# The dst-score look-up of a graph kernel: three number parts summed in PSUM by 24 matmuls of 16 columns in place of 8 of 48

## The chip, the cores and the metric

The kernel runs on one core of a Trainium2 chip. The metric is the device time of one execution in microseconds (us); the figure of a kernel is the median of its runs. A profile is one execution taken by the hardware profiler, with its own time. PE is the TensorE matmul stream, PEld its weight loads, DVE the VectorE, ACT the ScalarE, POOL the GpSimd, SP the SyncE; a q behind a name (DVEq, SPq) is the engine's instruction sequencer.

## The reference

Four graph layers run one after the other on 12,500 nodes of 64 features and 200,000 edges sorted by destination; each ends in a residual sum and a layer norm. The change touches only the fourth, an attention layer with 8 relations:

```python
h = x @ Wr                     # for each relation r
s = h @ a_src
d = h @ a_dst
e = leaky_relu(s[src] + d[dst], 0.2)
e = where(mask, e, -inf)
w = exp(e - segment_max(e, dst)[dst])
alpha = w / segment_sum(w, dst)[dst]
out = out + segment_sum(alpha[:, None] * h[src], dst) + br
```

For every edge the kernel needs, of its own relation, two numbers of its destination node: `d[dst]`, and the score of the node's self loop.

## The kernel before, in words

Edges are padded to 200,704 and cut into G = 196 groups of 1,024 (128 partitions times S = 8 slots); a step handles one group t. Passes 0 to 2 (the first three layers) each gather the source rows of every group with eight indirect DMAs issued by POOL (L640), build one-hot matrices on DVE (L1370), and sum rows by destination on PE (L1028). Pass 3 is the fourth layer. The same gather (L640, 8 per group, from `rel_d`) fetches the transformed row of each edge and its source score. ACT copies that score out (L819) and stores the gathered group to memory (L817), from where SP loads it again LAG = 32 steps later, when its attention weights are known.

The order of the steps of pass 3 is written out by hand (`behind_the_gather`): 56 steps unrolled, a hardware loop over bodies of 28, and 28 + 32 more unrolled, the last 32 without a gather. Each engine goes through its own list in order. In step t DVE does, in `look_share_and_scan`:

- `add_sums` of group t-33 (L1704): it waits for PE's aggregation of that group and adds the PSUM sum to `sum_t`; then `shares` of group t-32 (L1692, L1694), both from t = 32 on;
- `look` of group t: the relation's one-hot `toh` (L1669), a wait for the group's dst row (SP) and for ACT's score copy, then for each window of 128 destination nodes that the group touches (one, for a few groups two): `oht`, the one-hot of destinations by edge (L1677); `meanwhile`, which builds the one-hot `oh` of group t-31 (L1370, two halves); a wait for PE; `sel`, PE's result times `toh` (L1681); a sum over the last axis into `sel2` (L1685); and the addition into `score` (L1687). Behind the windows it signals `s_drused`;
- one piece of the softmax of a chunk of 14 groups (L1711 to L1781, from t = 14 on), a different piece in each step of the 14.

PE does in step t: `look` (L1127): 8 matmuls, one per slot, of the 128 x 128 one-hot `oht` (loaded as weights) with the table of that node window; then `aggregate` of group t-32 (L1135, 8 fp32 matmuls, which the trace shows as 16 passes); then, in some steps, the transposes and sums of the softmax (L1141, L1163). The table `dtab3` holds each fp32 number as three bf16 parts, laid out for one window as (c, k, r): 2 kinds of number, 3 parts, 8 relations, 48 columns. So PSUM receives 8 x 48 columns, and the multiplication by `toh` and the sum over (k, r) on DVE pick the relation and add the three parts.

SP, in `feed`, issues in order for each step: the reload of a stored group (L512, waits for ACT's weighted rows), the next dst row (L504, waits for `s_drused`), and the indices of group t+4 (L533). POOL waits for these indices and for a free slot of four.

Of the kernel before, what the change touches and what calls it, by code (L numbers as in the profile page):

```python
# [4 lines left out]
N, E, D, R = 12500, 200000, 64, 8  # L5
P, S = 128, 8
# [40 lines left out]
def program(nc, x, src_p, dst_p, type_p, weight_p, dst_f, type_f, dst_c, dst_w, type_w, edge_attr, weights, out):  # L47
    f32, i32, i16, bf16 = mybir.dt.float32, mybir.dt.int32, mybir.dt.int16, mybir.dt.bfloat16
    ALU, ACT, AX = mybir.AluOpType, mybir.ActivationFunctionType, mybir.AxisListType
# [8 lines left out]
    with ExitStack() as ctx:  # L58
        sb = lambda n, s, d=f32: ctx.enter_context(nc.sbuf_tensor(n, s, d))
# [20 lines left out]
        dstf, edge_w, typef = [sb(n, [P, G + 1, S]) for n in ("dstf", "edge_w", "typef")]  # L80
        trip, trip_s = sb("trip", [128, T * 3]), sb("trip_s", [128, T * 3])
        drow, oht = sb("drow", [128, 2, GE], i16), sb("oht", [128, S * W], bf16)
        toh, sel, sel2 = sb("toh", [P, 2, S, R]), sb("sel", [P, S, 2, 3 * R]), sb("sel2", [P, S, 2])
        own_rel, own_group = sb("own_rel", [CR, 1]), sb("own_group", [CR, CH])
        rec = sb("rec", [P, S * CH])

# [30 lines left out]
        dtab3 = trip_s[:, :].bitcast(bf16).rearrange("p (w v c k r) -> p w v c k r", w=NW, v=2, c=2, k=3)  # L117
# [21 lines left out]
        oht_tile = oht[:, :].rearrange("n (p s) -> n p s", s=S)  # L139
# [12 lines left out]
        p_sum, p_tr = p_all[:, 0:2, :], p_all[:, 2:4, :]  # L152
# [90 lines left out]
        def wait_reg(eng, s, v):  # L243

            eng.wait_ge(s, v)
            eng.sem_inc(s_turn, 1)

        def wait_for(eng, s, v):

            if isinstance(v, int):  # L250
                eng.wait_ge(s, v)
            else:
                wait_reg(eng, s, v)
# [39 lines left out]
        def group_windows(eng, table, g):  # L293
            v = eng.value_load(win[0:1, table, bass.ds(g, 1)], min_val=0, max_val=(NW * G << 16) - 1)  # L294
            return eng.snap((v >> 7) & 511), eng.snap((v & 127) + 1), eng.snap(v >> 16)

        def within(v, most):
            return nc.s_assert_within(v, 0, most, skip_runtime_bounds_check_because=(
                "a group's last window holds its largest dst, which is below NP"))
# [37 lines left out]
        def of_group(buf, g):  # L337
            return buf[:, bass.ds(g, 1), :].rearrange("p a s -> p (a s)")

        def bc(ap, *shape):  # L340
            return ap.to_broadcast(list(shape))

        def by_tile(ap, width):
            return bc(ap.unsqueeze(2), P, S, width)

        def nodes(b, width=BC, at=0):
            return bass.ds(b * BC + at, width)
# [573 lines left out]
        def _(pe):  # L921
            pe.wait_ge(s_const, 2)
            pe.wait_ge(s_cols, 1)
            for c in range(6):
                for a in range(2):
                    at, bank = (c % 2) * G + a * SG, p_b[0:1, 0, :] if c > 3 else p_a[0:1, c // 2, :]
                    ins = nc.tensor.matmul(bank[:, at:at + SG], wcols[:, c, a:a + 1], ident[0:SG, 0:SG],
                                           start=True, stop=True)
            ins.then_inc(s_rows, 1)
            pe.wait_ge(s_wload, 16 * (len(WEIGHTS) + 3))  # L930
            for r in range(R):
                ins = nc.tensor.matmul(p_tr[0:D, 0, 2 * r:2 * r + 2], wt["wrt"][:, r * D:(r + 1) * D],
                                       wt["att"][:, 2 * r:2 * r + 2], start=True, stop=True)
# [185 lines left out]
            def look(t):  # L1119
                first, cnt, cum = group_windows(pe, 2, t)  # L1120
                with pe.Fori(0, cnt) as k:
                    wait_reg(pe, s_oh[3][0], cum + k + 1)
                    w = within(first + k * 2, 2 * NW - 1)
                    table = dtab3.rearrange("p w v c k r -> p (w v) (c k r)")[:, bass.ds(w, 1), :]
                    table = table.rearrange("p a e -> p (a e)")
                    for s in range(S):
                        ins = nc.tensor.matmul(p_sum[:, 0, s * 6 * R:(s + 1) * 6 * R], oht_tile[:, :, s], table,  # L1127
                                               start=True, stop=True)
                    ins.then_inc(s_agg[3], 1)

            def aggregate(a, u):
# [43 lines left out]
            def look_and_sum(it, i, lo):  # L1175
                t = it * BODY + i
                if lo < G:
                    look(pe.snap(t) if not isinstance(it, int) else t)
                if lo >= LAG:
                    aggregate(t - LAG, i % 2)  # L1180
                k, j = chunk_of(it, i)
                if j == 1 and 2 * CH <= lo < G + 2 * CH:
                    back_sums(k - 1)
                if CH <= lo < G + CH:
                    for at, piece in ((2, lay_scores), (4, lay_self), (12, back_exponents)):
                        if j == at:
                            piece(k)
# [3 lines left out]
            with pe.If(out_of_order(pe)):  # L1191
# [20 lines left out]
                with pe.Fori(0, NI) as it:  # L1212
                    for u in range(2):
# [6 lines left out]
                        for h, bank in ((0, p_a), (1, p_b)):  # L1220
                            nc.tensor.matmul(bank[0:D, u, 0:HB], wd65[:, :], stage[0:D + 1, u, h * HB:(h + 1) * HB],
                                             start=True, stop=False)
                            ins = nc.tensor.matmul(bank[0:D, u, 0:HB], wj66[:, :], sum_t[0:D + 2, nodes(b, HB, h * HB)],
                                                   start=False, stop=True)
# [4 lines left out]
                with pe.Fori(0, G) as g:  # L1229
                    look(g)  # L1230
# [24 lines left out]
        def _(dve):  # L1255
# [410 lines left out]
            def look(t, u, loaded, meanwhile):  # L1666

                first, cnt, cum = group_windows(dve, 2, t)
                ch(vec.tensor_tensor(toh[:, 0, :, :], by_tile(of_group(typef, t), R),  # L1669
                                     bc(rel_col[0:P, :].unsqueeze(1), P, S, R), ALU.is_equal))  # L1670
                wait_for(dve, s_drow[u], loaded)
                wait_for(dve, s_scan_copy, t + 1)
                with dve.Fori(0, cnt) as k:  # L1673
                    ch2 = Chain(dve, s_vch)
                    ch2.start()
                    w = dve.snap(within(first + k * 2, 2 * NW - 1))
                    vec.tensor_scalar(oht[:, :], drow[:, u, :], half_col[:, bass.ds(w, 1)], None,  # L1677
                                      ALU.is_equal).then_inc(s_oh[3][0], 1)
                    meanwhile()
                    wait_reg(dve, s_agg[3], cum + k + 1)  # L1680
                    ch2(vec.tensor_tensor(  # L1681
                        sel[:, :, :, :].rearrange("p s c (k r) -> p s (c k) r", k=3),
                        p_sum[0:P, 0, 0:S * 6 * R].rearrange("p (s c r) -> p s c r", s=S, c=6),
                        bc(toh[:, 0, :, :].unsqueeze(2), P, S, 6, R), ALU.mult))
                    ch2(vec.tensor_reduce(out=sel2[:, :, :], in_=sel[:, :, :, :], op=ALU.add, axis=AX.X))  # L1685
                    part = score[0:P, bass.ds(t + 1, 1), :, :].rearrange("p a c s -> p s (a c)")
                    ch2(vec.tensor_tensor(part, part, sel2[:, :, :], ALU.add))  # L1687
                dve.sem_inc(s_drused, 1)
                ch.start()
# [95 lines left out]
            def look_share_and_scan(it, i, lo):  # L1785
                t, u = it * BODY + i, i % 2
                a, lo_a = t - LAG, lo - LAG
                ch.start()
                if lo_a >= 1:
                    add_sums(a - 1, within(group_windows(dve, 0, a - 1)[0], (NP - 1) // FW))  # L1790
                if lo_a >= 0:
                    shares(a, u)
                ahead = lambda: None
                if 0 <= lo_a + 1 < G:
                    at = within(group_windows(dve, 0, a + 1)[0], (NP - 1) // FW)
                    ahead = lambda: one_hot(a + 1, 1 - u, at)
                if lo < G:
                    look(dve.snap(t) if not isinstance(it, int) else t, u, it * (8 * BODY) + 16 * (i // 2 + 1), ahead)
                else:
                    ahead()  # L1800
                k, j = chunk_of(it, i)
                if 2 * CH <= lo < G + 2 * CH:
                    for at_step, piece in ((0, own_sums), (2, weights)):
                        if j == at_step:
                            piece(k - 1)
                if CH <= lo < G + CH:
                    pieces = {1: (widen,), 3: (others,), 4: (own_scores,), 5: (own_self,), 6: (with_self,), 7: (breaks,),
                              8: (most_so_far,), 9: (most_of_all,), 10: (gaps,), 11: (factors,), 12: (sum_so_far,),
                              13: (sum_of_all,)}
                    for piece in pieces.get(j, ()):  # L1810
                        piece(k)
# [67 lines left out]
            with dve.If(out_of_order(dve)):  # L1879
# [69 lines left out]
                with dve.Fori(0, G // 2) as it:  # L1949
                    for u in range(2):  # L1950
                        ch.start()
                        look(dve.snap(it * 2 + u), u, it * 16 + 16, lambda: None)
# [122 lines left out]
```

## Time and profile before

| | us |
|---|---|
| median of 3 runs (8739.13 to 8746.04) | 8743.21 |
| time of the profiled execution | 8745.72 |
| its span | 8743.8 |
| POOL busy | 6089.7 |
| PE busy | 3651.0 |
| DVE busy | 3073.6 |
| ACT busy | 751.9 |

The span leaves out 1.9 us of start and end around it. A busy time is the sum of an engine's instructions over the span; idle time of an engine costs something only where the work that sets the end waits for it. In a row of the timeline, what stands in brackets is the idle time of the engine ahead of the row and what ended it; "issue" is time for which the profile shows no wait.

### The profile page before, as it was taken

Reading aid. Unit: us, or ns where it says so; the run is one execution under the profiler, and the core shown is the slowest. Engines: PE = TensorE matmul, PEld = TensorE weight load, DVE = VectorE, ACT = ScalarE, POOL = GpSimd, SP = SyncE. Lnnn points to the kernel's source line nnn. Section 1 sums busy time; section 2 is a strip of 40 time slices with the busy share of each in tenths; the row PEclk is TensorE's granted clock in tenths of the full one; section 3 lists DMA queues with packets and bytes.
Section 4 is the critical chain, followed back from the end, with each engine's and each line's share of the span. In section 5 each row is a group of like instructions: output and inputs, shape, how many; then the busy total and the mean of one; then the engine's idle time right before and its main releaser. Section 6 shows DMA issues by size and latency. Waiting matters only on the chain.

```text
span 8743.8 us, 85342 instructions
## 1 busy us (share of the span) xinstructions
PE 3651.0 (42%) x17786; PEld 3194.5 (37%) x17787; DVE 3073.6 (35%) x5808; ACT 751.9 (9%) x2319; POOL 6089.7 (70%) x6325
## 2 busy tenths in 40 slices
PE   3343433333434444343434343443314544545466
PEld 2333333333333333332333333332214444444454
DVE  4323233333222222222111111114336555555665
ACT  0000000000000000000000000001102222222230
POOL 6777777776777777776777777772477777767704
PEclk7656556566565665656665656655656656656675
DMA  2111111112222222221111111112544444444421
GB/s 55 30 30 30 30 31 29 31 30 50 54 58 56 56 56 56 57 55 29 28 29 28 29 29 28 29 28 62 171 94 119 119 111 111 115 104 116 122 59 24
DMA packets 573732, 520.89 MB, mean 60 GB/s; under 512 B 355547, under 2 KB 355547, under 8 KB 573344
## 3 DMA queue, kind: packets, MB, share of 16 engines
q0 software_dynamic: 200704, 212.34, 14.1%
q1 hardware_dynamic: 344256, 245.95, 10.4%
q10 hardware_dynamic: 28384, 58.61, 1.8%
q14 instruction: 290, 2.38, 0.1%
q8 instruction: 98, 1.61, 0.1%
HBM read 414.85 MB, written 100.74 MB: 59 GB/s over the span
## 4 chain that ended last, share of the span: by engine, by line
POOL 55%; issue 24%; DVE 11%; DVEq 5%; DMA 2%; PE 2%; POOLq 1%; ACT 0%; SPq 0%; ACTq 0%
POOL gat L640 54%; DVEq L294 2%; DVE oh L1370 2%; DMA rel_d<-sum_t 1%; DVE sel L1681 1%; DVE sel L1685 1%; PE p_b L1135 1%; POOL trip_s L667 1%; POOL trip L667 1%; DVE sum_t L1704 1%; DVE toh L1692 0%; DVEq L1673 0%; DVEq L1677 0%; DVE toh L1669 0%; DMA gat<-rel_d,idx 0%
## 5 line engine op out<-in xcount | busy, mean ns | idle before, releaser
L640 POOL DMA_INDIRECT gat<-x_d,idx x3136 | 2966.5, 946 | 1009.6 <-issue 1009.6
L1028 PE MATMUL p_all<-oh,msg 128*66 128x128 f32 (+1 forms) x6272 | 1405.2, 417 | 2382.4 <-DVE oh L1370 2382.4
L1028 PEld LDWEIGHTS p_all<-oh,msg 128*66 128x66 f32 (+1 forms) x6272 | 1273.7, 228 | 2521.5 <-issue 2157.3
L640 POOL DMA_INDIRECT gat<-rel_d,idx x1568 | 1535.0, 979 | 814.2 <-issue 732.1
L640 POOL DMA_INDIRECT gat<-in_x,idx x1568 | 1486.0, 948 | 495.7 <-issue 486.5
L1370 DVE SCALAR_TENSOR_TENSOR oh<-dstf,fine_col,p_b 128x512 f32<-128x512 f32 x1578 | 1107.4, 743 | 392.0 <-issue 363.4
L1028 PE MATMUL p_all<-oh,gat 128*64 128x128 f32 x3136 | 703.2, 417 | 1183.4 <-DMA gat<-x_d,idx 1151.2
L1028 PEld LDWEIGHTS p_all<-oh,gat 128*64 128x64 f32 x3136 | 636.5, 225 | 1259.2 <-issue 1061.7
L1135 PE MATMUL p_b<-oh,msg 128*72 128x128 f32 x3136 | 658.9, 398 | 76.6 <-DVE msg L1694 50.6
L1135 PEld LDWEIGHTS p_b<-oh,msg 128*72 128x72 f32 x3136 | 600.5, 225 | 93.4 <-issue 80.0
L1127 PE MATMUL p_all<-trip_s,oht 128*128 x1616 | 139.4, 237 | 1172.9 <-DVE oht L1677 1172.2
L1462 DVE TENSOR_TENSOR sum_t<-sum_t,p_all 64x128 f32 (+1 forms) x588 | 162.1, 276 | 1297.4 <-PE p_all L1028 1294.4
L1530 DVE TENSOR_TENSOR ea<-ea,gat 128x512 f32<-128x512 f32 x196 | 136.3, 695 | 1350.7 <-DMA gat<-x_d,idx 1350.7
L1127 PEld LDWEIGHTS p_all<-trip_s,oht 128*128 128x128 bf16 x1616 | 117.2, 166 | 1223.0 <-issue 1223.0
L830 ACT ACTIVATE msg<-ea,edge_w 128x64 f32<-128x64 f32 x1568 | 396.0, 334 | 1171.1 <-DMA ea<-he_d 1076.6
L1483 DVE COPY msg<-edge_w 128x8 f32 (+1 forms) x196 | 34.8, 177 | 1259.0 <-DMA gat<-in_x,idx 1258.6
L747 ACT ACTIVATE msg<-ea 128x512 f32<-128x512 f32 x196 | 123.3, 629 | 1821.7 <-DVE ea L1530 1821.7
L667 POOL TENSOR_TENSOR trip<-trip 128x1792 f32<-128x1792 f32 (+2 forms) x21 | 50.2, 2390 | 257.1 <-DVEq L1996 254.6
L1677 DVE TENSOR_SCALAR oht<-drow,half_col 128x1024 bf16<-128x1024 int16 x202 | 101.9, 505 | 262.4 <-DVE toh L1669 134.4
L760 ACT ACTIVATE work<-p_all 65x896 f32<-65x896 f32 x14 | 12.8, 914 | 1959.8 <-PE p_all L956 1959.8
L1681 DVE TENSOR_TENSOR sel<-p_all,toh 128x384 f32<-128x384 f32 x202 | 112.5, 557 | 66.1 <-PE p_all L1127 49.0
L1484 DVE TENSOR_TENSOR msg<-gat,edge_w 128x512 f32<-128x512 f32 x196 | 134.2, 685 | 0.0
(273 smaller groups left out, 3201.7 us busy)
## 6 DMA issues: line engine op xcount, KB each, us to landing
he_d<-gat ACTq DMA_DIRECT2D x196, 288.0 KB
ea<-he_d SPq DMA_DIRECT2D x196, 288.0 KB
ea<-in_edge_attr SPq DMA_DIRECT2D x196, 256.0 KB, 2.7
gat<-x_d,idx POOLq DMA_INDIRECT x3136
drow<-dst_d SPq DMA_DIRECT2D x196, 256.0 KB, 3.6
rel_d<-sum_t SPq DMA_DIRECT2D x14, 2016.0 KB, 7.1
gat<-in_x,idx POOLq DMA_INDIRECT x1568
gat<-rel_d,idx POOLq DMA_INDIRECT x1568
```

What stands on the lines that cost most here:

```text
L294: v = eng.value_load(win[0:1, table, bass.ds(g, 1)], min_val=0, max_val=(NW * G << 16) - 1)
L640: nc.gpsimd.indirect_dma_start(out=gat[:, q, s, 0:width], out_offset=None, in_=table, in_offset=bass.IndirectOffsetOnAxis(ap=idx[:, q, s:s ...
L667: nc.gpsimd.tensor_tensor(v[:, :, 0:width], v[:, :, 0:width], v[:, :, width:2 * width], ALU.add)\
L830: ins = nc.scalar.activation(msg[:, u, s, 0:D], hre[:, u, s, 0:D], ACT.Identity, scale=edge_w[:, bass.ds(a, 1), s])
L1028: ins = nc.tensor.matmul(p_sum[0:width, c % 2, 0:W], lhs(s), oh[:, c % 2, s, :], start=(s == 0), stop=(s == S - 1))
L1127: ins = nc.tensor.matmul(p_sum[:, 0, s * 6 * R:(s + 1) * 6 * R], oht_tile[:, :, s], table, start=True, stop=True)
L1135: ins = nc.tensor.matmul(p_b[0:HROW, 0, 0:W], msg[:, u, s, :], oh[:, u, s, :], start=(s == 0), stop=(s == S - 1))
L1370: return vec.scalar_tensor_tensor(out=oh[:, u, cut, :], in0=bc(dst.unsqueeze(2), P, S // 2, W), scalar=fine_col[0:P, bass.ds(at, 1)], in1= ...
L1462: return vec.tensor_tensor(part, part, p_sum[0:width, (c - 1) % 2, 0:W], ALU.add)
L1484: vec.tensor_tensor(msg[:, c % 2, :, 0:D], gat[:, q, :, 0:D], by_tile(w, D), ALU.mult)\
L1530: vec.tensor_tensor(ea[:, q, :, :], ea[:, q, :, :], gat[:, q, :, 0:D], ALU.add).then_inc(s_pre, 1)
L1681: ch2(vec.tensor_tensor(sel[:, :, :, :].rearrange("p s c (k r) -> p s (c k) r", k=3), p_sum[0:P, 0, 0:S * 6 * R].rearrange("p (s c r) -> p ...
```

## The change

PE multiplies each slot's one-hot with the three parts one after the other, 16 columns (2 kinds, 8 relations) each, and lets PSUM accumulate them; the whole output is 8 x 16 columns. Only the first matmul of a window sets `start`. DVE multiplies and sums 128 elements per partition in place of 384.

```diff
-        ... sel ... = ... sb("sel", [P, S, 2, 3 * R]) ...
+        ... sel ... = ... sb("sel", [P, S, 2, R]) ...
 # PE, look
-                    table = dtab3.rearrange("p w v c k r -> p (w v) (c k r)")[:, bass.ds(w, 1), :]
-                    table = table.rearrange("p a e -> p (a e)")
+                    table = dtab3.rearrange("p w v c k r -> p (w v) c k r")[:, bass.ds(w, 1), :, :, :]
+                    table = table.rearrange("p a c k r -> p (a c) k r")
                     for s in range(S):
-                        ins = nc.tensor.matmul(p_sum[:, 0, s * 6 * R:(s + 1) * 6 * R], oht_tile[:, :, s], table,
-                                               start=True, stop=True)
+                        for part in range(3):
+                            ins = nc.tensor.matmul(p_sum[:, 0, s * 2 * R:(s + 1) * 2 * R], oht_tile[:, :, s],
+                                                   table[:, :, part, :], start=(s == part == 0),
+                                                   stop=(s == S - 1 and part == 2))
                     ins.then_inc(s_agg[3], 1)
 # DVE, look
                     ch2(vec.tensor_tensor(
-                        sel[:, :, :, :].rearrange("p s c (k r) -> p s (c k) r", k=3),
-                        p_sum[0:P, 0, 0:S * 6 * R].rearrange("p (s c r) -> p s c r", s=S, c=6),
-                        bc(toh[:, 0, :, :].unsqueeze(2), P, S, 6, R), ALU.mult))
+                        sel[:, :, :, :], p_sum[0:P, 0, 0:S * 2 * R].rearrange("p (s c r) -> p s c r", s=S, c=2),
+                        bc(toh[:, 0, :, :].unsqueeze(2), P, S, 2, R), ALU.mult))
                     ch2(vec.tensor_reduce(out=sel2[:, :, :], in_=sel[:, :, :, :], op=ALU.add, axis=AX.X))
```

## Rows read from the trace of the kernel before

**Rows 1.** The page's chain that ended last, by engine, as shares of the span.
```profile
POOL 55%; issue 24%; DVE 11%; DVEq 5%; DMA 2%; PE 2%; POOLq 1%; ACT 0%; SPq 0%; ACTq 0%
```

**Rows 2.** L1677 (`oht`), 6221 to 6562 us: what its engine waited for (us, times).
```profile
  remote: 104.8, 26
```

**Rows 3.** The same line, 6562 to 8330 us.
```profile
  DVE toh L1669: 129.3, 146
  ACT trip L819: 17.3, 18
```

**Rows 4.** L1681, 6562 to 8330 us: ns min/median/max, first and last start.
```profile
L1681 DVE TENSOR_TENSOR sel<-p_all,toh x169: 548/558/559, 6564.5 to 8329.5; 128x384 f32<-128x384 f32 x169
```

**Rows 5.** POOL's groups, 6562 to 8310 us: count | busy us, mean ns | idle us before.
```profile
L640 POOL DMA_INDIRECT gat<-rel_d,idx x1301 | 1276.6, 981 | 471.9 <-issue 390.4 <-DMA idx<-key_d 81.5
```

**Rows 6.** Timeline of one step, from 7092.9 us: start, duration, engine, instructions.
```profile
7092.93 0.48 DVE L1677 TENSOR_SCALAR oht<-drow,half_col 128x1024 bf16<-128x1024 int16 x1 [0.99 <-DVE toh L1669]
7093.33 1.40 DVE L1370 SCALAR_TENSOR_TENSOR oh<-dstf,fine_col,p_b 128x512 f32<-128x512 f32 x2
7093.98 0.58 PEld L1127 LDWEIGHTS p_all<-trip_s,oht 128*128 128x128 bf16 x8 [5.82 <-issue]
7093.98 0.70 PE L1127 MATMUL p_all<-trip_s,oht 128*128 x8 [5.44 <-DVE oht L1677]
...
7094.83 0.56 DVE L1681 TENSOR_TENSOR sel<-p_all,toh 128x384 f32<-128x384 f32 x1
...
7094.88 3.66 PE L1135 MATMUL p_b<-oh,msg 128*72 128x128 f32 x16 [0.20 <-issue]
7095.42 0.55 DVE L1685 TENSOR_REDUCE sel<-sel 128x16 f32<-128x384 f32 x1
...
7100.72 0.28 DVE L1704 TENSOR_TENSOR sum_t<-sum_t,p_b 72x128 f32 x1 [1.14 <-issue]
```

**Rows 7.** L1127 over the whole span: durations of one, ns min/median/max.
```profile
L1127 PEld LDWEIGHTS p_all<-trip_s,oht x1616: 140/168/283, 6252.3 to 8329.0; 128*128 128x128 bf16 x180
L1127 PE MATMUL p_all<-trip_s,oht x1616: 198/236/261, 6252.3 to 8329.1; 128*128 x180
```

**Rows 8.** Timeline at 8084 us, a look behind transposes: PE, then PEld.
```profile
8084.29 0.63 PE L1127 MATMUL p_all<-trip_s,oht 128*128 x8
...
8084.20 0.61 PEld L1127 LDWEIGHTS p_all<-trip_s,oht 128*128 128x128 bf16 x8
```

**Rows 9.** Stretches: us, busy of PE, PEld, DVE, ACT, POOL, then granted clock.
```profile
7299.96:7301.43 1.47, 1.47 (x18) 1.47 (x16) 0.62 (x3) 0.00 (x0) 1.17 (x2) 1.00 0.81 223
8084.20:8084.92 0.72, 0.72 (x13) 0.72 (x13) 0.72 (x2) 0.45 (x1) 0.63 (x1) 1.00 0.99 221
7093.98:7094.68 0.70, 0.70 (x8) 0.58 (x8) 0.70 (x2) 0.32 (x2) 0.39 (x2) 0.50 0.90 346
```

**Rows 10.** Timeline at 7300 us: weight loads of 112 columns (their matmuls have 8).
```profile
7299.96 1.47 PEld L1141 LDWEIGHTS p_a<-ident,xs 128*112 128x112 f32 x14
```

**Rows 11.** DVE's groups by shape, 6562 to 8330 us: count | busy us, mean ns.
```profile
L1681 DVE TENSOR_TENSOR sel<-p_all,toh 128x384 f32<-128x384 f32 x169 | 94.2, 557 | 19.9 <-PE p_all L1127 4.4 <-issue 0.2
L1685 DVE TENSOR_REDUCE sel<-sel 128x16 f32<-128x384 f32 x168 | 92.9, 553 | 5.8
...
L1704 DVE TENSOR_TENSOR sum_t<-sum_t,p_b 72x128 f32 x163 | 46.1, 283 | 174.9 <-issue 114.7 <-PE p_b L1135 27.5 <-DVE dtab L1748 4.2
...
L1692 DVE TENSOR_TENSOR toh<-typef,rel_col 128x64 f32<-128x64 f32 x163 | 36.8, 226 | 17.8
```

**Rows 12.** DVE's groups by shape, 8490 to 8743 us: a reduce of 448.
```profile
L2005 DVE TENSOR_REDUCE r<-work 128x7 f32<-128x448 f32 x14 | 8.5, 609 | 0.0
```

**Rows 13.** Timeline of a step with a short piece: PE, then DVE.
```profile
7495.28 3.66 PE L1135 MATMUL p_b<-oh,msg 128*72 128x128 f32 x16 [0.36 <-issue]
...
7499.46 0.28 DVE L1704 TENSOR_TENSOR sum_t<-sum_t,p_b 72x128 f32 x1 [1.14 <-PE p_b L1135]
```

**Rows 14.** Timeline of DVE in a step whose look follows softmax transposes.
```profile
7152.80 0.56 DVE L1681 TENSOR_TENSOR sel<-p_all,toh 128x384 f32<-128x384 f32 x1 [0.48 <-PE p_all L1127]
```

More of the change, by code:

```diff
@@ L82, in program @@
         drow, oht = sb("drow", [128, 2, GE], i16), sb("oht", [128, S * W], bf16)
-        toh, sel, sel2 = sb("toh", [P, 2, S, R]), sb("sel", [P, S, 2, 3 * R]), sb("sel2", [P, S, 2])
+        toh, sel, sel2 = sb("toh", [P, 2, S, R]), sb("sel", [P, S, 2, R]), sb("sel2", [P, S, 2])
         own_rel, own_group = sb("own_rel", [CR, 1]), sb("own_group", [CR, CH])
```

## The prediction

> **What bounds the kernel now.** I read the chain that ended last first: over the whole span it is mostly POOL [rows 1], which issues the gathers of all four passes. The change touches only the look-up of pass 3, so the question is who sets the pace there. For that I asked what the vector engine waits for ahead of `oht` (L1677), the first work of a look. Before 6562 us, steps 0 to 31, it waited 26 times for a remote event, 104.8 us in all [rows 2], about 4 us a time. What it needs there is the gathered group, so POOL paces these steps. From 6562 us on that wait is gone: of 169 windows 146 began behind the engine's own `toh`, and 18 behind ACT's score copy with less than 1 us each [rows 3]. Now POOL waits instead: 81.5 us for `idx` [rows 5], which SP issues in each step behind the dst row that waits for DVE's `s_drused`. The rates agree. POOL alone needs (1276.6 + 390.4)/1301 x 8 = 10.25 us for the 8 gathers of a group [rows 5]; the looks follow each other in 1765/163 = 10.8 us [rows 4]. So from t = 32 to 195, 164 groups with 169 windows [rows 4], DVE's chain sets the time; what lengthens a step lengthens the kernel. The 32 steps after the last gather have no look and don't change.
>
> Next, what within a look sets the start of `sel` (L1681) [rows 6]. `oh` ends at 7094.73, PE's look at 7094.68, `sel` starts at 7094.83. Both are done just before it: PE has no slack left. Where PE's look began late, behind transposes, DVE stood 0.48 us ahead of `sel` [rows 14]. PE's added time goes into the step one for one.
>
> **The change, part by part.**
>
> *PE's look.* 8 pairs of weight load and matmul become 24; each matmul instruction in the trace has its own load, 1616 of each [rows 7], and I take that to hold for three matmuls with the same weights too. What does a pair cost? The 8 loads took 0.58 us and one takes 168 ns, so (0.58 - 0.168)/7 = 59 ns from one to the next; the matmuls (0.70 - 0.236)/7 = 66 ns [rows 6, 7], at a granted clock of 0.50 [rows 9], the 1.2 GHz level. The telling row is a look that ran at clock 1.00 [rows 9], 2.4 GHz: matmuls (0.63 - 0.198)/7 = 62 ns, loads (0.61 - 0.168)/7 = 63 ns [rows 7, 8]. Had the columns set the price, it would have halved. It didn't, so something that doesn't follow the clock sets it, and a third of the columns should not make a pair cheaper. Mean of the four: 62.5 ns. The new look lasts 23 x 62.5 + 198 = 1.64 us, against 0.70: +0.94 us. Bounds: 23 x 59 + 198 = 1.56 (+0.86) and 23 x 66 + 236 = 1.75 (+1.05).
>
> The Trainium skill (TensorE: Matmul & The Clock Gate, section Back-to-back issue gap) gives matmuls of 1 to 64 columns a floor of about 25 ns, or about 62 ns where its sequencer's firmware decodes each. By an estimate from the first figure 24 matmuls would take some 0.6 us and the look would not grow; by the second it grows as above, and the look at clock 1.00 speaks for the second.
>
> *DVE behind it.* `sel` falls from 384 to 128 elements per partition. The nearest row is `add_sums` with 128 elements and PSUM as an input, 283 ns; a line through 64 elements at 226 ns and 384 at 557 ns gives 292 [rows 11]. I take 288: 0.27 us saved. The reduce falls from 384 to 128 elements, still 16 sums: 553 ns less 256 x 1.03 (the slope of that line) is 289; by the slope to the reduce of 448 elements in 609 ns [rows 12], 0.875, it would be 329. The first is nearer, since the other reduce has 7 sums: 0.26 us saved. Together 0.53 (0.49 to 0.54).
>
> *Sum for a step.* +0.94 - 0.53 = +0.41 us until `s_drused`, x 169 = +69 us (0.32 x 169 = 54 to 0.56 x 169 = 95). SP's dst row, indices and reload all follow `s_drused` and shift by the same 0.41; behind them POOL has the slack of the 81.5 us and ACT's weighting keeps its distance to PE.
>
> *Wait that comes next.* `aggregate` stands behind the look on PE and ends 0.94 later, while DVE comes to `add_sums` only 0.41 later: 0.53 us of its slack are used up. In one step aggregation ended 2.2 us ahead of `add_sums` [rows 6], in another only 0.5 [rows 13], both with the same 1.14 us of idle time. 27.5 us of that idle time ended on PE [rows 11], at 1.14 each in 24 steps; if each of these now waits 0.53 more, 13 us. A look behind transposes [rows 14], at most one in each of 12 chunks, can lose 0.53 too, 6 us. Zero to 19, I take 10.
>
> *Steps 0 to 31.* The 33 windows before 6562 gain 0.41 us each, covered by 4 us of waiting for the gather [rows 2]; without that cover they would cost 14 us. The larger program, 32 more PE instructions per look, I cost at nothing: PE has idle time ahead of most looks, 5.44 us in one step [rows 6].
>
> Sum: +69 + 10 = +79 us. The profiled execution took 8745.72 us, 2.5 above the median of the runs; on the median, 8743 + 79 = **8822 us**. The bounds together are +54 and +114.
>
> **The rivals.**
>
> *A pair gets cheaper with its columns: faster.* If 16 columns cost a third of 48, 24 pairs take the old 0.70 us and DVE keeps its 0.53 us: 169 x 0.53 = 90 us, of which POOL at 10.25 us per group lets through about 75: 8668 us. It decides from the point where the look grows by less than 0.53: (0.70 + 0.53 - 0.20)/23 = 45 ns per pair. For it: nothing in the trace has 16 columns or repeats its weights, so loads could be cheaper there. Against it: the look at clock 1.00.
>
> *No change.* A pair at 41 to 49 ns, or POOL covering more than I think: it paces pass 3 at 10.25 against 10.8 us, a margin of 5%. About 8743 us.
>
> *A pair gets dearer: much slower.* The rows nearest in columns are L1141's, 8 columns wide: 14 loads in 1.47 us [rows 10], 105 ns each, at clock 1.00 [rows 9]. 24 of them take 2.5 us, +1.8 - 0.53 = 1.3 us x 169 = 215, and waits: 8968 us. Three matmuls in a row into the same PSUM columns would work the same way if each waited for the last. Against it: those are fp32 loads, a form the look doesn't have, and L1135 adds 16 passes into the same columns in 3.66 us, at 229 ns each no more than its longer passes explain.
>
> **How the numbers follow.** The forecast has 0.80, faster 0.07, no change 0.05, much slower 0.08. By itself the forecast spans 8797 to 8857. A measurement of this kernel can tell about 0.2%, 17 us, from no change, and all of that span lies above it: slower 0.88, same 0.05, faster 0.07. For 8 in 10 I widen it by about 20 us on either side, for the fixed part of DVE's two instructions and for how well the waits are covered: 8780 to 8880. The other cases, 0.2 together, stay outside.
>
> **What would show it.** In the profile after: PE's L1127 with 4848 matmuls, a look of 1.6 to 1.7 us where it was 0.7; `sel` waiting for PE in nearly all of 202 windows, some 0.9 us each; `sel` and the reduce near 0.29 us; looks 11.2 to 11.3 us apart; POOL's wait for `idx` up from 81.5 to about 150 us; passes 0 to 2 and the last 32 steps unchanged. It would be wrong if the look stayed under 1.2 us, if DVE's `oht` waited for the gather again, or if `add_sums` waited over 0.5 us in most steps.

## The result: 1.1% slower, and the profile after

The changed kernel took 8837.4 us (median of 6 runs, 8831.67 to 8845.13), the kernel before 8743.44 us beside it (6 runs, 8739.13 to 8746.04). The ratio is 1.0108, with a 95% interval of 1.0095 to 1.0121: +94 us, where the forecast was +79. The profiled execution took 8844.94 us, its span is 8843.1. In the changed kernel and in those made from it the lines of the look stand one or two further down: PE's look is L1128, `oht` L1679, `sel` L1683, `add_sums` L1705.

First the page's chain that ended last, by engine, which answers to [rows 1]:

```profile
POOL 52%; issue 24%; DVE 11%; PE 6%; DVEq 5%; DMA 2%; POOLq 0%; ACT 0%; SPq 0%; ACTq 0%
```

PE went from 2% to 6%, POOL from 55% to 52%: PE has entered the chain. Where it did so is seen in one step of the timeline (start, duration, engine, line, instructions; in brackets the idle time ahead and what ended it), which answers to [rows 6]:

```profile
7163.48 0.48 DVE L1679 TENSOR_SCALAR oht<-drow,half_col 128x1024 bf16<-128x1024 int16 x1 [1.31 <-DVE toh L1671]
7163.89 1.40 DVE L1372 SCALAR_TENSOR_TENSOR oh<-dstf,fine_col,p_b 128x512 f32<-128x512 f32 x2
...
7164.53 1.68 PEld L1128 LDWEIGHTS p_all<-trip_s,oht 128*128 128x128 bf16 x24 [6.27 <-issue]
7164.54 1.77 PE L1128 MATMUL p_all<-trip_s,oht 128*128 x24 [6.04 <-DVE oht L1679]
...
7166.16 3.67 PE L1137 MATMUL p_b<-oh,msg 128*72 128x128 f32 x16
7166.45 0.29 DVE L1683 TENSOR_TENSOR sel<-p_all,toh 128x128 f32<-128x128 f32 x1 [1.17 <-PE p_all L1128]
7166.78 0.29 DVE L1686 TENSOR_REDUCE sel<-sel 128x16 f32<-128x128 f32 x1
...
7171.12 0.28 DVE L1705 TENSOR_TENSOR sum_t<-sum_t,p_b 72x128 f32 x1 [1.23 <-issue]
```

`oh` ends at 7165.29, but PE's look now ends at 7166.31, and DVE stands 1.17 us ahead of `sel`. The look lasts 1.77 us in place of 0.70. Behind it the aggregation begins without a gap, 0.15 us before the end of the look's last row; before it began 0.20 us after [rows 6].

The groups of DVE (count | busy us, mean ns | idle us before) from 6562 to 8430 us, to be held against [rows 11]:

```profile
L1683 DVE TENSOR_TENSOR sel<-p_all,toh 128x128 f32<-128x128 f32 x169 | 49.3, 291 | 207.4 <-PE p_all L1128 202.6 <-issue 4.8
L1686 DVE TENSOR_REDUCE sel<-sel 128x16 f32<-128x128 f32 x169 | 48.4, 286 | 5.7
L1705 DVE TENSOR_TENSOR sum_t<-sum_t,p_b 72x128 f32 x163 | 46.1, 283 | 174.8 <-issue 104.7 <-PE p_b L1137 46.9 <-DVE dtab L1749 4.2
```

`sel` fell from 557 to 291 ns and the sum from 553 to 286: 0.53 us saved in a window. Against it `sel` waits 202.6 us for PE, 1.2 us each time, where it waited 4.4 us in all. And `add_sums` stands idle for 174.8 us where it stood 174.9: nothing new there, though the share put down to PE rose from 27.5 to 46.9. POOL, from 6562 to 8410 us, passes the delay on as a longer wait for the indices, 173.9 us against 81.5 [rows 5]:

```profile
L640 POOL DMA_INDIRECT gat<-rel_d,idx x1310 | 1273.9, 972 | 566.5 <-issue 392.6 <-DMA idx<-key_d 173.9
```

Where did the 99.3 us between the two profiled spans come from? The line of `oht` over the first 34 windows gives first and last start (behind the durations min/median/max); before, then after:

```profile
L1677 DVE TENSOR_SCALAR oht<-drow,half_col x34: 485/486/726, 6251.2 to 6562.6; 128x1024 bf16<-128x1024 int16 x34
```

```profile
L1679 DVE TENSOR_SCALAR oht<-drow,half_col x34: 485/486/700, 6262.1 to 6573.9; 128x1024 bf16<-128x1024 int16 x34
```

The first look came 10.9 us later; nothing is changed ahead of it, and in the profiled executions of the experiments it came anywhere from 6256 to 6271 us. The 33 windows behind it took 311.8 us against 311.4: hidden. From the 34th `oht` to the last the timeline gives 1853.8 us against 1764.9, 88.9 us more, which is 0.53 us for each of 168 windows. From there to the end of the span it is 415.4 against 416.3. So the change's own cost in the trace is 89 us, all in the stretch that DVE paces.

### The profile page after: what moved, and what is told of

Read it like the earlier page. It is cut to its first block, busy times and chain, and to the rows that moved or that the text cites. A ratio compares the mean times of both kernels' runs of the same rounds, so it can differ in the third digit from the quotient of the medians.

```text
span 8843.1 us, 92210 instructions
## 1 busy us (share of the span) xinstructions
PE 3829.2 (43%) x21018; PEld 3410.5 (39%) x21019; DVE 2967.7 (34%) x5808; ACT 750.3 (8%) x2319; POOL 6083.1 (69%) x6325
## 4 chain that ended last, share of the span: by engine, by line
POOL 52%; issue 24%; DVE 11%; PE 6%; DVEq 5%; DMA 2%; POOLq 0%; ACT 0%; SPq 0%; ACTq 0%
POOL gat L640 51%; PE p_all L1128 3%; DVEq L294 3%; DVE oht L1679 1%; PE p_b L1137 1%; DMA rel_d<-sum_t 1%; DVE sum_t L1705 1%; POOL trip_s L667 1%; POOL trip L667 1%; DVE sel L1683 1%; DVE sel L1686 1%; DVE toh L1693 0%; DVEq L1675 0%; DVEq L1679 0%; DVE toh L1671 0%
## 5 line engine op out<-in xcount | busy, mean ns | idle before, releaser
L1128 PE MATMUL p_all<-trip_s,oht 128*128 x4848 | 357.7, 208 | 1089.4 <-DVE oht L1679 1088.2
L1128 PEld LDWEIGHTS p_all<-trip_s,oht 128*128 128x128 bf16 x4848 | 339.0, 165 | 1142.5 <-issue 1140.2
L1679 DVE TENSOR_SCALAR oht<-drow,half_col 128x1024 bf16<-128x1024 int16 x202 | 102.3, 506 | 245.5 <-DVE toh L1671 132.1
L1683 DVE TENSOR_TENSOR sel<-p_all,toh 128x128 f32<-128x128 f32 x202 | 58.9, 291 | 288.9 <-PE p_all L1128 281.6
```

Source lines behind the costliest of these rows:

```text
L1128: ins = nc.tensor.matmul(p_sum[:, 0, s * 2 * R:(s + 1) * 2 * R], oht_tile[:, :, s], table[:, :, part, :], start=(s == part == 0), stop=(s ...
L1683: ch2(vec.tensor_tensor(sel[:, :, :, :], p_sum[0:P, 0, 0:S * 2 * R].rearrange("p (s c r) -> p s c r", s=S, c=2), bc(toh[:, 0, :, :].unsque ...
```

## The experiments

pe_alone, dve_alone, few_columns and two_parts were timed beside the kernel before on one chip (8760.5 us there), part_outer, wide_24, cover_after and cover_before on another (8757.3), same_part and cover_part_outer on a third (8758.6); each difference is to the kernel before on the same chip. What leaves out parts of the computation is named at its place.

To read them I cut DVE's step at four places of its timeline: the start of `oht`, the start of `sel`, the end of the addition into `score`, and the start of the next `add_sums`. Means over the 160 steps with one window each behind the 36th look, in us:

| kernel | us against before | oht to sel | sel to score | to add_sums | add_sums to oht | step |
|---|---|---|---|---|---|---|
| before | | 1.94 | 1.44 | 3.93 | 3.38 | 10.70 |
| the change | +94 | 3.06 | 0.91 | 3.91 | 3.36 | 11.23 |
| pe_alone | +183 | 3.04 | 1.45 | 3.90 | 3.36 | 11.75 |
| dve_alone | -57 | 1.96 | 0.91 | 3.99 | 3.46 | 10.32 |
| two_parts | +2 | 2.49 | 0.91 | 3.93 | 3.38 | 10.71 |
| wide_24 | +158 | 2.92 | 1.44 | 3.91 | 3.36 | 11.62 |
| part_outer | +67 | 2.90 | 0.91 | 3.92 | 3.37 | 11.10 |
| same_part | +67 | 2.91 | 0.91 | 3.93 | 3.36 | 11.11 |
| cover_after | +9 | 3.09 | 0.91 | 3.91 | 2.72 | 10.63 |
| cover_before | +46 | 2.80 | 1.44 | 3.92 | 2.70 | 10.87 |
| cover_part_outer | -14 | 2.95 | 0.91 | 3.92 | 2.73 | 10.51 |

**pe_alone**: PE's half of the change, each matmul into 16 columns of its own, nothing accumulated; DVE multiplies and sums 384 elements as before.

```diff
-    matmul(p_sum[:, 0, s*2*R:(s+1)*2*R], oht_tile[:, :, s], table[:, :, part, :], start=(s == part == 0), ...)
+    matmul(p_sum[:, 0, (s*3+part)*2*R:(s*3+part+1)*2*R], oht_tile[:, :, s], table[:, :, part, :], start=True, stop=True)
```

> The PE side of the change alone: 24 matmuls of 16 columns, each into its own 16 columns of PSUM (48 per slot as before the change, nothing accumulated), and DVE multiplies and sums 384 elements as before. Theory A (each of 24 pairs of load and matmul costs about 67 ns whatever it adds to, and the look's growth goes one for one into DVE's step in 169 windows): look 1.76 us as in the changed kernel, 8743 + 169 x 1.07 = 8924 us (8905 to 8940). Rival B (the three matmuls into the same columns wait for each other, so accumulation is what made the look 0.13 us longer than I had costed): look 1.64 us or less, 8743 + 169 x 0.94 = 8902 us or less.

8943.32 us, ratio 1.021 (1.0193 to 1.0227): +183 us. Its look, in the timeline:

```profile
7134.73 1.68 PEld L1128 LDWEIGHTS p_all<-trip_s,oht 128*128 128x128 bf16 x24 [6.51 <-issue]
7134.74 1.77 PE L1128 MATMUL p_all<-trip_s,oht 128*128 x24 [6.13 <-DVE oht L1679]
```

As long as in the changed kernel, to the hundredth: letting PSUM accumulate neither costs nor saves anything. The stretch from `oht` to `sel` grew by 1.10 us and nothing else did.

**dve_alone**: DVE's half; PE's 8 matmuls as before, DVE takes part 0 alone.

```diff
-    sel = p_sum[... 0:S*6*R] as (s c r), c=6     * toh
+    sel = p_sum[... 0:S*6*R] as (s c k r)[:, :, :, 0, :] * toh
```

> The DVE side alone: PE does 8 matmuls of 48 columns as before, DVE multiplies and sums only the first of the three parts, 128 elements; it leaves the two lower parts of each number out. Theory A: DVE's step falls by 0.53 us in 169 windows, 90 us, of which POOL's pace of 10.25 us per group lets 60 to 80 through: 8665 to 8685 us, with DVE waiting for the gather again in many steps. Rival (POOL covers all of it): 8743 us.

8703.45 us, ratio 0.9936 (0.992 to 0.9953): -57 us. 0.53 us less in 169 windows would be -90. Much of the missing third is POOL's: what `oht` waits for (us, times), to be held against [rows 3], and POOL's group, against [rows 5]:

```profile
  DVE toh L1669: 131.8, 143
  remote: 18.5, 7
  ACT trip L819: 13.6, 14
...
```

```profile
L640 POOL DMA_INDIRECT gat<-rel_d,idx x1306 | 1272.3, 974 | 427.3 <-issue 387.0 <-DMA idx<-key_d 40.3
```

The wait for the gather is back in 7 windows, put down as remote: in each of them ACT's copy of the gathered scores ended 0.73 to 0.74 us before `oht`. The idle time ahead of `oht` grew by 17 us in all (150.6 to 167.9, from the 34th `oht` to the last); the rest is spread over smaller gaps. POOL's wait for the indices is down to 40.3 us, and the step of 10.32 us is close to POOL's (1272.3 + 387.0)/1306 x 8 = 10.16. Taken together, +183 and the uncapped -90 give the +94 of the change: the two halves add up.

**few_columns**: 8 matmuls of 16 columns, part 0 alone.

```diff
-    for part in range(3):
+    for part in range(1):
```

> 8 matmuls of 16 columns (first part only, the two lower parts are left out) and DVE at 128 elements: against the run with DVE's side alone only the columns of each matmul change, from 48 to 16. Theory A (a pair does not get cheaper with its columns): look 0.65 to 0.70 us, the time within 8 us of the run with DVE's side alone. Rival (a pair follows its columns): look 0.35 us.

8700.54 us, ratio 0.9934 (0.9917 to 0.995), 3 us from dve_alone. Its 8 loads take 0.58 us and its look 0.66, against 0.58 and 0.69 with 48 columns (means). A third of the columns saves 0.03 us of a look; the pairs follow each other no faster. The rival of the cheap pair is gone.

**two_parts**: 16 pairs for a window, the lowest part left out.

```diff
-    for part in range(3):
+    for part in range(2):
```

> The changed kernel with two parts in place of three, 16 pairs per window (the lowest part is left out). Theory A: look 15 x 67 + 208 = 1.21 us, +0.52 us against the kernel before, -0.53 us on DVE, so about no change: 8743 us (8730 to 8760). Rival C (what costs is PE's crowding with aggregation and transposes behind the look, not DVE's wait for it): half of the changed kernel's 94 us, about 8790 us.

8762.99 us, ratio 1.0003 (0.9994 to 1.0013). 8 pairs more cost 0.55 us from `oht` to `sel`, DVE's two instructions save 0.53: break-even, as the sum of a step says.

**part_outer** and **wide_24** ask what a pair costs. The first exchanges the two loops, so that no two matmuls in a row have the same weights or the same columns of PSUM; the second issues each of the old 48-column matmuls three times, with all of DVE's old work.

```diff
 # part_outer, on the change
-    for s in range(S):
-        for part in range(3):
+    for part in range(3):
+        for s in range(S):
 # wide_24, on the kernel before
     for s in range(S):
+        for again in range(3):
             matmul(p_sum[:, 0, s*6*R:(s+1)*6*R], oht_tile[:, :, s], table, start=True, stop=True)
```

> The changed kernel with the loops over slots and parts exchanged: the same 24 pairs, but no two in a row with the same weights or into the same PSUM columns. Theory A (every matmul has its load, and neither the repeated weights nor the accumulation costs or saves): as the change, +94 us, within 15, look 1.75 to 1.8 us. Rival C (three matmuls in a row into the same columns wait for each other, or the repeated load is dear): the look falls to 23 x 62.5 + 208 ns = 1.65 us or less, +75 us or less. Rival D (a repeated load is cheaper): it grows, over +110 us.

> The kernel before with each of its 8 matmuls of 48 columns issued three times, each with its load; DVE as before. Theory A (the pair sets the price, not its columns): look 1.8 us, +170 to +200 us, as with 24 pairs of 16 columns and the old DVE work (+183). Rival E (at the 1.2 GHz level columns count, and the 16 columns of the change brought their part): 32 columns more by 0.83 ns each, 27 ns per pair, look 2.4 us, some +280 us.

part_outer: 8824.6 us, ratio 1.0076 (1.006 to 1.0091), +67. wide_24: 8915.66 us, ratio 1.0179 (1.0164 to 1.0195), +158. A look of each in the timeline, part_outer's loads and matmuls, then wide_24's:

```profile
7100.84 1.53 PEld L1128 LDWEIGHTS p_all<-trip_s,oht 128*128 128x128 bf16 x24 [6.89 <-issue]
7100.85 1.62 PE L1128 MATMUL p_all<-trip_s,oht 128*128 x24 [6.51 <-DVE oht L1679]
```

```profile
7110.59 1.54 PEld L1128 LDWEIGHTS p_all<-trip_s,oht 128*128 128x128 bf16 x24 [7.69 <-issue]
7110.59 1.65 PE L1128 MATMUL p_all<-trip_s,oht 128*128 x24 [7.46 <-DVE oht L1678]
```

Both missed what my theory said. part_outer came out as rival C had it, but rival C's reason does not hold: wide_24 repeats weights and columns three times in a row, and its loads are as quick, 1.54 us, with three times the columns. So neither 48 columns nor repeated weights nor one PSUM target is dear. What the slow ones, the change and pe_alone with 1.68 us, share is that each matmul reads another block of the table than the one ahead of it. part_outer changes the block twice in a look, wide_24 never.

**same_part** takes that away from the change and leaves repeated weights, narrow columns and accumulation: all three matmuls of a slot read part 0.

```diff
-    table[:, :, part, :], start=(s == part == 0),
+    table[:, :, 0, :], start=(s == part == 0),
```

> The changed kernel with all three matmuls of a slot reading part 0 of the table; parts 1 and 2 are left out of the computation. Theory G (the price of a pair is 59 ns and 6 ns more where the matmul reads another block of the table than the one ahead of it): the loads of a look take 1.53 us in place of 1.67, the look 1.62, +60 to +75 us, as part_outer. Rival H (it is the repeated weights together with narrow columns): they stay at 1.67, the look at 1.77, +94 us within 12.

8825.53 us, ratio 1.0079 (1.0064 to 1.0095), +67: the time and the loads are as theory G had them.

```profile
7098.45 1.54 PEld L1128 LDWEIGHTS p_all<-trip_s,oht 128*128 128x128 bf16 x24 [6.83 <-issue]
```

But theory G's reason does not hold: no pair costs 6 ns more. The starts of the single loads, as medians over the 202 looks, lie 130, 129 and 39 ns apart at the head of a look of the changed kernel, and then 60 ns each to its end, though the block changes with every one of them. In part_outer, same_part and wide_24 they lie 39, 62 to 63 and 60 ns apart, and then 60 too. So a pair costs 60 ns in all of them, and the whole difference, 0.14 us a look, lies ahead of the second and the third pair.

What is added there is a register instruction of PE's sequencer on the line of the look. The trace has as many in a look as the look reads blocks of the table: 1 in the kernel before, wide_24 and same_part, 2 in two_parts, 3 in the change, pe_alone and part_outer. In the changed kernel, then part_outer, then same_part:

```profile
L1128 PEldq FUSED_REGOPS  x606: 51/51/130, 6262.9 to 8428.9; - x152
```

```profile
L1128 PEldq FUSED_REGOPS  x606: 51/51/130, 6264.5 to 8407.7; - x152
```

```profile
L1128 PEldq FUSED_REGOPS  x202: 120/130/131, 6263.5 to 8406.9; - x101
```

The first runs ahead of the look. The other two begin 0.03 and 0.16 us after the first load, in the change and in part_outer alike (medians). In the change the second and the third load come 0.13 and 0.26 us after the first, behind these instructions; in part_outer, where eight pairs read the first block, they come at 0.04 and 0.10 us, and the stream does not stop. two_parts, with one such instruction inside the look, has one long spacing, 129 ns. That the two instructions cost the 0.14 us is shown as far as their place, number and time go. What they compute isn't in the trace; the address of a block is the likely reading. No run works these addresses out ahead of the look while the block still changes with each matmul.

**cover_after** and **cover_before** test whether the cost is DVE's waiting. DVE's `toh` of the look and the two instructions of the next group's shares move from ahead of `oht` to behind `oh`, in front of the wait for PE, in the change and in the kernel before.

```diff
 # look, DVE
-    ch(toh[:, 0] of group t)                     # ahead of the window loop
     oht ...
-    meanwhile()
+    meanwhile(ch2)                               # oh, then toh[:, 1] and msg of group a + 1
+    ch2(toh[:, 0] of group t)
     wait_reg(dve, s_agg[3], cum + k + 1)
 # step
     add_sums(a - 1, ...)
-    shares(a, u)
+    dve.sem_inc(s_more, 1)
```

> The changed kernel, with DVE's relation one-hot of the look and the two instructions of the shares of the next group moved into the time in which DVE waits for PE's look. Theory A (DVE waits 1.2 us per window for 24 pairs; POOL's 10.25 us per group is the floor): 0.74 us of work and some 0.3 to 0.7 us of gaps leave a step of 11.34 us, which comes to POOL's pace: 40 to 80 us faster than before, sel's wait for PE down from 1.2 to 0.1 to 0.3 us, oht waiting for the gather in many steps again. Rival B (the added time is not DVE's wait for the look but something else that grew, such as the larger program of PE or the transfers): the moved work saves its gaps alone, and the kernel stays 30 to 60 us slower than before.

> The kernel before, with the same move. There DVE waits hardly at all for PE, so the 0.74 us move from one place of DVE's list to another and only the gaps go. Theory A: 0.3 to 0.5 us of gaps per window, 40 to 75 us faster than before, and within 25 us of the changed kernel with the same move, as POOL's pace is the floor of both. Rival B: the changed kernel with the move stays about 90 us behind this one.

cover_after: 8766.6 us, ratio 1.0011 (1.0002 to 1.002), +9. cover_before: 8802.9 us, ratio 1.0053 (1.004 to 1.0067), +46. No number of mine was met. The groups of DVE from 6562 to 8330 us, cover_after, then cover_before:

```profile
L1677 DVE TENSOR_SCALAR oht<-drow,half_col 128x1024 bf16<-128x1024 int16 x169 | 87.7, 519 | 407.0 <-remote 382.1 <-ACT trip L819 20.0 <-DVE trip L1688 4.9
L1683 DVE TENSOR_TENSOR sel<-p_all,toh 128x128 f32<-128x128 f32 x169 | 49.2, 291 | 109.7 <-PE p_all L1128 104.8 <-issue 2.5 <-DVE toh L1680 2.5
```

```profile
L1681 DVE TENSOR_TENSOR sel<-p_all,toh 128x384 f32<-128x384 f32 x165 | 91.9, 557 | 58.7 <-DVE toh L1678 57.8 <-PE p_all L1127 1.0
```

In cover_after the wait of `sel` for PE halves, from 202.6 to 104.8 us, `oht` to `sel` takes 3.09 us with the moved work in it and 3.06 without, and 85 us of the change's 94 are gone, more than the 34 to 64 that rival B left for the gaps: the cost was DVE's waiting. But the step fell by 0.60 us and not by 1.1, so DVE, not POOL, still paces it. The reason stands in the last column of the table: taking three instructions of 0.68 us in all out from between `add_sums` and `oht` shortens that stretch by 0.64 to 0.68 us, and none of the gaps around them. One step of cover_part_outer, below, shows what is left there: 2.46 us in which DVE itself does nothing, put down to a remote event. In the changed kernel the same gaps in sum, 0.15 and 0.12 around the shares, 1.35 ahead of `toh` and 0.99 ahead of `oht`, come to 2.61:

```profile
7171.12 0.28 DVE L1705 TENSOR_TENSOR sum_t<-sum_t,p_b 72x128 f32 x1 [1.23 <-issue]
7171.55 0.23 DVE L1693 TENSOR_TENSOR toh<-typef,rel_col 128x64 f32<-128x64 f32 x1
7171.90 0.23 DVE L1695 TENSOR_TENSOR msg<-toh,edge_w 128x64 f32<-128x64 f32 x1
7173.48 0.23 DVE L1671 TENSOR_TENSOR toh<-typef,rel_col 128x64 f32<-128x64 f32 x1 [1.35 <-issue]
7174.69 0.65 DVE L1679 TENSOR_SCALAR oht<-drow,half_col 128x1024 bf16<-128x1024 int16 x1 [0.99 <-DVE toh L1671]
```

So the gaps go with the step and not with the instructions. What fills them is DVE's sequencer: in both steps its own instructions follow each other from `add_sums` to `oht`, the longest of them two loads from `win`, 0.3 us each. Those of the line L294, in the step of cover_part_outer:

```profile
L294 DVEq FUSED_REGOPS  x4: 57/124/197, 7103.1 to 7104.3; - x4
L294 DVEq TENSOR_LOAD <-win x2: 302/309/316, 7103.2 to 7104.0; - x2
```

The move also has a cost that the table doesn't hold. cover_after's step is 0.07 us shorter than that of the kernel before, and its windows from the 34th `oht` to the last take 1756.9 us against 1764.9; yet the kernel is 9 us slower. From the last `oht` to the end it takes 432.3 us against 416.3 (432.9 in cover_before). The steps there have no look, and the move lengthens them, near the end from 3.2 to 4.1 us; why, no run here shows.

In cover_before the moved work has nothing to hide behind, since PE is done: `oht` to `sel` grows by 0.86, more than the 0.68 that is gained. The pair shows one thing more. With the cover in both, the change makes the kernel faster: 8766.6 against 8802.9 us, -36. There PE's look costs 3.09 - 2.80 = 0.29 us and DVE saves 0.53, 0.24 x 169 = 41.

**cover_part_outer** puts the two that helped together.

> The changed kernel with both the move of cover_after and the loop order of part_outer. Theory A (the stretch from oht to sel is the later of PE's look and DVE's own work there): PE's look ends 0.14 us earlier, DVE's own 2.80 us as in cover_before lie 0.1 us below it; the stretch falls from 3.09 to 2.9 us, the step from 10.63 to 10.45 us, 169 x 0.17 = 29 us below cover_after: 5 to 30 us faster than before. Rival F (cover_after was no longer held by PE's look but by the transfers of the dst row and the indices): as cover_after, 0 to 15 us slower than before.

8744.94 us, ratio 0.9986 (0.9977 to 0.9995): -14 us, inside what theory A gave. From the 34th `oht` to the last it takes 1736.6 us against 1764.9, 28 us less, and the end takes back 18. A step of it in the timeline of DVE:

```profile
7102.72 0.28 DVE L1705 TENSOR_TENSOR sum_t<-sum_t,p_b 72x128 f32 x1 [1.15 <-issue]
7105.46 0.51 DVE L1677 TENSOR_SCALAR oht<-drow,half_col 128x1024 bf16<-128x1024 int16 x1 [2.46 <-remote]
7105.89 1.39 DVE L1372 SCALAR_TENSOR_TENSOR oh<-dstf,fine_col,p_b 128x512 f32<-128x512 f32 x2
7107.21 0.21 DVE L1693 TENSOR_TENSOR toh<-typef,rel_col 128x64 f32<-128x64 f32 x1
7107.55 0.23 DVE L1695 TENSOR_TENSOR msg<-toh,edge_w 128x64 f32<-128x64 f32 x1
7107.69 0.22 DVE L1680 TENSOR_TENSOR toh<-typef,rel_col 128x64 f32<-128x64 f32 x1
7108.32 0.29 DVE L1683 TENSOR_TENSOR sel<-p_all,toh 128x128 f32<-128x128 f32 x1 [0.42 <-PE p_all L1128]
```

The wait for PE is 0.42 us here. This version computes all that the reference does and is the only such version here whose whole interval lies below the kernel before; but its gain is within the 0.2% that can hardly be told from no change.

## Why the prediction held, and the terms that were off

**What sets the pace** held. From the 34th window on DVE's chain paced the kernel, and every change to it came out in the time; dve_alone came close to POOL's floor, as [rows 5] said. The steps before it hid their part: 0.4 us in 33 windows.

**PE's growth goes into DVE's step one for one** held: +1.07 us of look, +1.12 from `oht` to `sel`.

**The price of a pair** held: I took 62.5 ns, and the loads lie 60 ns apart in every kernel here. By it the look came to 1.64 us; part_outer's, in which nothing else comes in, lasts 1.62.

**The larger program** was the term that was mis-sized. I put it at nothing, since PE is idle ahead of most looks. But two register instructions that it adds stand inside the look, at its head, and the second and the third pair come 0.14 us late there. So the look grew by 1.07 us in place of 0.94, a little over the upper bound of 1.05: 0.13 x 169 = 22 us.

That the price of a pair does not follow the clock, the reason for which I put the cheap pair aside, is seen directly in the changed kernel. Stretches over the loads of two looks (us, busy of PE, PEld, DVE, ACT, POOL, granted clock):

```profile
7186.57:7188.25 1.68, 1.68 (x25) 1.68 (x26) 0.74 (x2) 1.24 (x3) 1.20 (x2) 1.00 0.65 174
7164.53:7166.21 1.68, 1.67 (x25) 1.68 (x25) 0.76 (x2) 0.00 (x0) 1.22 (x2) 0.50 0.38 108
```

24 loads took 1.68 us at a granted clock of 1.00, the 2.4 GHz level, and at 0.50, the 1.2 GHz level; behind the third pair the loads are 60 ns apart in both. Of the two figures in the Trainium skill (TensorE: Matmul & The Clock Gate, section Back-to-back issue gap) the trace agrees with that of firmware decode, about 62 ns, within 2; that firmware decode is the reason no run here shows. The floor of 25 ns is reached in no look here: the shortest spacing of two loads is 36 ns.

**DVE's saving** was 0.533 us, forecast 0.53. The line through the rows of `add_sums` and `sel` [rows 11] carried both instructions.

**The wait of `add_sums`**, +10 us in the sum, did not come. Two things were wrong in it. The 24 steps whose idle time ended on PE [rows 11] were not held up by PE: their idle time was the same 1.14 us as in other steps, and the aggregation had ended 0.52 to 1.00 us ahead of `add_sums`. And I let the aggregation end 0.94 later because it stands behind the look. But in the kernel before it started behind `oh`, the one-hot that it reads, which ended after the look in 91% of the steps; in the changed kernel `oh` is done some 1.04 us before the look is. So part of the longer look was time that the aggregation had waited anyway. Measured from `oht`, it ends 0.91 us later (mean of 163 steps: 5.43, then 6.34) and `add_sums` starts 0.56 later. The slack between them falls from 1.89 to 1.53 us, by 0.36 and not by 0.53, and is under 0.35 us in 4 steps alone.

Together: +22 for the look and -10 for the wait make +91 of the forecast's +79, and the trace shows +89. The sign, the stretch and the mechanism of `sel`'s wait were as put down. Either error alone would have left the time inside the range; that the forecast is 15 us off and not more is luck, as the two partly cancel. Four of the numbers named as signs were too low, since the look was: it lasts 1.77 us and not 1.6 to 1.7, `sel` waits 1.2 us and not 0.9, the looks are 1853.8/163 = 11.4 us apart and not 11.2 to 11.3, and POOL's wait for `idx` is 174 us and not 150. The sign for `add_sums` cannot be read from its idle time, which was 174.9/163 = 1.07 us a step before the change as well.

**The rivals.** A cheap pair fell with few_columns, no change with the result. A dearer pair by accumulation fell with pe_alone. What was general in that rival, a look made longer by something that no row of before shows, came true in small: 0.14 us, not 0.9.

## What to carry to other kernels

Before work moves from one engine to another, ask which of the two stands still at the place where they meet: here DVE had 0.53 us to gain and PE, with no slack at that wait, 1.07 us to lose, and the same change gains 36 us where DVE has other work to put in front of the wait. For short matmuls count instructions, not columns: in wide_24 and part_outer 24 pairs cost nearly the same with 48 columns and with 16. Count the sequencer's register instructions among them too, and order the loops so that the next matmuls do not wait for them: that alone, part_outer against the change, is worth some 27 us here. Work taken from between two others is worth its time only where the gaps go with it, so measure a stretch from end to end before and after, and the steps that lack the stretch as well.

## What the runs showed of the hardware

- A pair of weight load and matmul costs 60 ns, with 16 columns or 48, with fresh weights or repeated ones, with the same block of the table or another, at a granted clock of 0.50 or 1.00.
- Register instructions of PE's sequencer at the head of a look can hold back the matmuls behind them: with a block of its own for each of the first three pairs, the second and the third load start 130 and 129 ns after the one ahead, in place of 39 and 62. Where eight pairs read the first block, the same instructions cost nothing that shows (24 loads: 1.68 us against 1.53).
- Weights that are the same three times in a row are loaded three times: 4848 loads for 4848 matmuls in the changed kernel.
- Accumulating into the same PSUM columns in consecutive matmuls took no time that shows: 1.77 us for 24 with it and without it.
- Idle time that the profile puts down to a remote event need not be a wait for one: ahead of `oht` it lies between 2.40 and 2.60 us in 97 of 169 steps of cover_part_outer. In the step shown ACT's last score copy had ended 9.6 us before `oht`, and SP had issued the dst row 6.6 us before it; DVE's sequencer was at work all the while. The changed kernel has nearly the same time there, 2.6 us, under other names.
